# Decay exponents of a chunked scan: small matrix products, or a DMA broadcast and a bias on ScalarE

## The diff under test

The cumulated steps of each head are laid in DRAM as three rows of 128 for each sequence: those of chunk 1, the sum over chunk 1 and into chunk 2, and those of chunk 2. For each pair of heads one DMA broadcasts 1,536 such numbers (6 KB) to all 128 partitions, straight into the buffer `decay`, of which there are four in place of three. On ScalarE `drops` subtracts the row's own cumulated step as a bias of a Relu, in eight small instructions for a pair (four of 128x256, four of 128x128); the biases come with the steps `dt` in a second half of `dtg`. One Exp over 128x1536 follows, where two (128x512, 128x1024) stood. The 6-row matmuls are gone, and with them three PSUM banks; with `ob` they make the four banks `pr`, one for each token tile of the output projection, in which both halves of its contraction accumulate. ScalarE's copy of the first half and VectorE's sum of the two are gone, and VectorE reads the bank where it read `part` in SBUF. In the set-up, eight transposes and two copies make the biases, and four of the gate tiles stay in SBUF and are not stored to DRAM and read back.

```diff
 
-        cs_scr = nc.dram_tensor("cs_scr", [3, 2, NH, 4, P], F32).ap()
-        dt_scr = nc.dram_tensor("dt_scr", [P, G, P], F32).ap()
-        gate_scr = nc.dram_tensor("gate_scr", [T, H], F32).ap()
+        cs_scr = nc.dram_tensor("cs_scr", [2, NH, 2, 3 * P], F32).ap()
+        dt_scr = nc.dram_tensor("dt_scr", [P, G, 2, 2 * P // 2], F32).ap()
+        gate_scr = nc.dram_tensor("gate_scr", [T // 2, H], F32).ap()
...
         pj = [psum(f"pj{i}", [P, H]) for i in range(2)]
-        seg = psum("seg", [P, 3, H])
+        pr = [psum(f"pr{i}", [P, H]) for i in range(4)]
         sc = psum("sc", [P, H])
         tb = psum("tb", [P, H])
-        ob = psum("ob", [P, H])
-        fbank = [[pj[0][:, :], pj[1][:, :]], [seg[:, 0, :], seg[:, 1, :]]]
+        ob = pr[3]
...
             def load_exponents(g, half, n):
-                if isinstance(g, int) and g == half == 0 and n < 2:
-                    sp.wait_ge(S["ones"], 2)
-                    sp.wait_ge(S["rows"], 2)
-                sp.wait_ge(S["segs"], at(g, half, NJ, n - 1))
+                sp.wait_ge(S["y"], at(g, half, NJ, n - NDEC + 1))
                 heads = slice(g * GH + 2 * n, g * GH + 2 * n + 2) if isinstance(g, int) else bass.ds(g * GH + 2 * n, 2)
-                seqs = slice(2 * half, 2 * half + 2)
-                for blk in range(3):
-                    p0 = 32 * blk
-                    nc.sync.dma_start(f32(rowt[n % 2][p0:p0 + 2].rearrange("k h x -> k (h x)")),
-                                      cs_scr[min(blk, 1), :, heads, seqs, :]).then_inc(s_rc[n % 2], 16)
-                    nc.sync.dma_start(f32(colt[n % 2][p0 + 2:p0 + ROWS].rearrange("k b l -> k (b l)")),
-                                      cs_scr[(0, 2, 1)[blk], :, heads, seqs, :]).then_inc(s_rc[n % 2], 16)
+                nc.sync.dma_start(decay[:, n % NDEC].rearrange("p q c -> p (q c)"),
+                                  cs_scr[half, heads].rearrange("h b c -> (h b c)").partition_broadcast(P)
+                                  ).then_inc(s_dec[n % NDEC], 16)
 
             def load_dt(g, half):
                 sp.wait_ge(S["xdt"], at(g, half, NJ, -NJ))
                 gs = slice(g, g + 1) if isinstance(g, int) else bass.ds(g, 1)
-                src = dt_scr[:, gs, half * 64:(half + 1) * 64].rearrange("p o x -> p (o x)")
-                nc.sync.dma_start(dtg[:, half].rearrange("p t h -> p (t h)"), src).then_inc(s_dt[half], 16)
+                sp.wait_ge(S["exp"], at(g, half, NJ, -NJ))
+                src = dt_scr[:, gs, half, :].rearrange("p o x -> p (o x)")
...
             def cumulate():
                 pe.wait_ge(S["dtv"], CS)
                 for i in range(NTT):
...
-                pe.wait_ge(S["tail"], 16 * 6)
                 for b in range(4):
-                    mm = nc.tensor.matmul(seg[:, 2, b * P:(b + 1) * P], dA[:, 2 * b, :], ngt, start=True, stop=True)
+                    both = pr[2][:, b * P:(b + 1) * P]
+                    nc.tensor.matmul(both, dA[:, 2 * b, :], tri3[:, P:2 * P], start=True, stop=False)
+                    mm = nc.tensor.matmul(both, dA[:, 2 * b + 1, :], tri3[:, 0:P], start=False, stop=True)
                 mm.then_inc(S["cs_p"], 1)
+
+                pe.wait_ge(S["cs_c"], 2)
+                for i in range(NTT):
+                    mm = nc.tensor.transpose((sc[:, :], ob[:, :])[i // 4][:, (i % 4) * P:(i % 4 + 1) * P],
+                                             cs_t[:, i // 2, 2 * (i % 2), :], ident)
+                    if i % 4 == 3:
+                        mm.then_inc(S["cs_T"], 1)
...
             def bc_products(g, half):
                 pe.wait_ge(S["silu"], at(g, half, NX, 2))
-                pe.wait_ge(S["exp"], at(g, half, NJ, -1))
+
+                before = (g, 0) if half == 1 else (g - 1, 1)
+                pe.wait_ge(S["acc"], at(*before, 4, 3))
                 for b in range(2):
                     t0 = 2 * b * P
...
-            def exponents(g, half, n):
-
-                if n == NJ - 1 and not is_last(g, half):
-                    pe.wait_ge(S["gm"], at(g, half, 2, 4))
-                if n == 0:
-                    pe.wait_ge(S["gm"], at(g, half, 2, 2))
-                pe.wait_ge(S["exp"], at(g, half, NJ, n))
-                pe.wait_ge(s_rc[n % 2], g * (8 * 96) + 96 * (4 * half + n // 2 + 1))
-                for b in range(2):
-                    for blk in range(3):
-                        rows = slice(32 * blk, 32 * blk + ROWS)
-                        mm = nc.tensor.matmul(
-                            seg[:, blk, b * 2 * P:(b + 1) * 2 * P].rearrange("p (h l) -> p h l", h=2),
-                            colt[n % 2][rows, b, :], rowt[n % 2][rows, :, b * P:(b + 1) * P], start=True, stop=True)
-                mm.then_inc(S["segs"], 1)
 
             def x_turn(g, half, j):
                 pe.wait_ge(S["silu"], at(g, half, NX, j + 3))
...
@@ -661,42 +629,28 @@
                 mm.then_inc(S["msp"], 1)
 
 
+            def out_part(t, pairs):
+                for k in pairs:
+                    mm = product(pr[t][:, :], yT_hi[:, k, t * P:(t + 1) * P], yT_lo[:, k, t * P:(t + 1) * P],
+                                 wo_hi[:, k, :], wo_lo[:, k, :], k == 0, k == NJ - 1)
+                return mm
+
             def out_first(g, half, t):
                 if t == 0:
                     pe.wait_ge(S["ylo"], at(g, half, NJ, 4))
-                    pe.wait_ge(S["pb"], at(g, half, 4, 0))
                     if half == 0:
                         pe.wait_ge(S["ol"], oindex(g, 4))
-                if is_last(g, half):
-                    if t == 1:
-                        pe.wait_ge(S["exp"], at(G, 0, NJ, 0))
-                    out_last(t, range(4))
-                    return
-                pe.wait_ge(S["pa"], at(g, half, 4, t))
-                for k in range(4):
-                    mm = product(ob[:, :], yT_hi[:, k, t * P:(t + 1) * P], yT_lo[:, k, t * P:(t + 1) * P],
-                                 wo_hi[:, k, :], wo_lo[:, k, :], k == 0, k == 3)
-                mm.then_inc(S["o"], 1)
-
-
-            def out_last(t, pairs):
-                for k in pairs:
-                    mm = product(last_bank[t], yT_hi[:, k, t * P:(t + 1) * P], yT_lo[:, k, t * P:(t + 1) * P],
-                                 wo_hi[:, k, :], wo_lo[:, k, :], k == 0, k == NJ - 1)
-                if pairs[-1] == NJ - 1:
-                    mm.then_inc(S["o"], 1)
+                pe.wait_ge(S["acc"], at(g, half, 4, t + 1))
+                if t == 1 and not is_last(g, half):
+                    pe.wait_ge(S["gm"], at(*following(g, half), 2, 2))
+                out_part(t, range(4)).then_inc(S["o"], 1)
 
             def out_second(g, half, t):
                 if t == 0:
                     pe.wait_ge(S["ylo"], at(g, half, NJ, NJ))
-                    pe.wait_ge(S["pa"], at(g, half, 4, 4))
                     if half == 0:
                         pe.wait_ge(S["ol"], oindex(g, NJ))
-                pe.wait_ge(S["pb"], at(g, half, 4, t))
-                for k in range(4, NJ):
-                    mm = product(ob[:, :], yT_hi[:, k, t * P:(t + 1) * P], yT_lo[:, k, t * P:(t + 1) * P],
-                                 wo_hi[:, k, :], wo_lo[:, k, :], k == 4, k == NJ - 1)
-                mm.then_inc(S["o"], 1)
+                out_part(t, range(4, NJ)).then_inc(S["o"], 1)
 
             def out_of_step(g, half, s):
...
@@ -722,18 +676,12 @@
                     x_turn(*pair(g, half, s + 1))
                 if has_pair(g, half, s):
                     scan(g, half, s)
-                if s != 5 and has_pair(g, half, s + 2):
-                    exponents(*pair(g, half, s + 2))
                 if len(mine) > 1:
                     channel_block(g, half, mine[1])
                 if with_out:
                     out_of_step(g, half, s)
-                if s == 5 and has_pair(g, half, s + 2):
-                    exponents(*pair(g, half, s + 2))
 
             for s in range(4, NJ):
...
+            def drops(g, half, n, late):
+                if n == 0 and not late:
+                    act.wait_ge(s_dt[half], 16 * g + 16)
+                if not late:
+                    act.wait_ge(s_dec[n % NDEC], g * (16 * 4) + 16 * (2 * half + n // NDEC + 1))
+                for h in range(2):
+                    for b in range(2):
+                        d = decay[:, n % NDEC, 2 * h + b, 2 * P if late else 0:3 * P if late else 2 * P]
+                        ins = nc.scalar.activation(d, d, ACT.Relu, scale=-1.0,
+                                                   bias=dtg[:, half, 1, 2 * b + late, 2 * n + h:2 * n + h + 1])
+                if late:
+                    ins.then_inc(S["drop"], 1)
+
             def decays(g, half, n):
-                d = decay[:, n % NDEC].rearrange("p q (k l) -> p k q l", k=3)
-                x = seg[:, :, :].rearrange("p k (q l) -> p k q l", q=4)
-                act.wait_ge(S["segs"], at(g, half, NJ, n + 1))
-
```

(98 more changed lines are left out.)

131 lines of the change are left out of this document (55 added, 76 removed).

## The program it belongs to

```python
dA = dt * A                                  # per head, A = -(head + 1)
cs = jnp.cumsum(dA, axis=-1)                 # within a chunk of 128
seg = cs[..., :, None] - cs[..., None, :]
Lmat = jnp.where(tri, jnp.exp(seg), 0.0)
scores = einsum('bclhn,bcshn->bchls', C, B) * Lmat
Ydiag = einsum('bchls,bcshp->bclhp', scores, x * dt)
# the state carried from chunk 1 of a sequence to chunk 2 adds Yoff
y = Ydiag + Yoff + x * D
yg = y * silu(gate)                          # rms norm per group of 1,024 channels
out = (yg * rstd * norm_w) @ out_proj_w.T
```

## Where the time went without the edit

| what | before |
|---|---|
| median of 3 runs | 1723.97 us |
| the profiled execution: its time, and its span | 1722.46 us, 1720.3 us |
| TensorE matmuls busy | 1666.3 us (97%) |
| VectorE busy | 1493.5 us (87%) |
| ScalarE busy | 1024.7 us (60%) |
| GpSimd busy | 925.0 us (54%) |
| chain that ended last, by engine | PE 76%, DVE 15%, issue 6%, ACT 2% |
| DMA: moved, mean rate | 121.39 MB, 71 GB/s |

### One profiled run, no edit

The page is one execution under the profiler, slowest core; times in us unless marked ns, Lnnn a source line. Parts: engine busy times, 40 slices in busy tenths (PEclk is TensorE's granted clock), DMA queues, the critical chain, the costliest instruction groups (busy, mean ns, idle before and its releaser), DMA issues.

```text
span 1720.3 us, 31308 instructions
## 1 busy us (share of the span) xinstructions
PE 1666.3 (97%) x9236; PEld 1306.1 (76%) x9236; DVE 1493.5 (87%) x1729; ACT 1024.7 (60%) x1597; POOL 925.0 (54%) x593
## 2 busy tenths in 40 slices
PE   7699989999999999999999999999999999999998
PEld 5477867777777777777777777777777777777776
DVE  6533698898999899998999899988999899989998
ACT  4233476666665666666666667666666666566662
POOL 2442265555565555555555555555565555556553
PEclk9799999999999999999999999999999999999999
DMA  3332222212221222222221222212222122112223
GB/s 121 110 98 70 76 76 71 65 52 61 78 70 52 61 75 73 59 58 65 73 71 52 65 73 71 64 47 75 75 59 58 59 73 77 51 59 71 76 64 117
DMA packets 73458, 121.39 MB, mean 71 GB/s; under 512 B 12366, under 2 KB 17870, under 8 KB 73252
## 3 DMA queue, kind: packets, MB, share of 16 engines
q1 hardware_dynamic: 72676, 117.92, 23.2%
q10 hardware_dynamic: 576, 1.05, 0.2%
HBM read 112.64 MB, written 6.29 MB: 69 GB/s over the span
## 4 chain that ended last, share of the span: by engine, by line
PE 76%; DVE 15%; issue 6%; ACT 2%; DVEq 0%; DMA 0%; ACTq 0%; SPq 0%
PE pj L477 13%; PE pj L479 13%; PE pj L478 13%; PE sc L647 6%; PE ob L477 6%; PE ob L478 5%; PE ob L479 5%; DVE conv L1267 4%; PE seg L626 3%; PE tb L636 3%; PE sc L651 3%; DVE decay L1295 2%; DVE wo_lo L1331 2%; DVE xc L1281 1%; PE seg L477 1%
## 5 line engine op out<-in xcount | busy, mean ns | idle before, releaser
L1004 POOL TENSOR_TENSOR w_lo<-stg,w_hi 128x512 fp32r<-128x512 f32 x316 | 513.9, 1627 | 428.7 <-ACT w_hi L872 335.7
L477 PE MATMUL pj<-xT_hi,w_hi 128*128 128x512 f32 x1208 | 480.3, 398 | 7.6 <-DVE conv L1267 5.8
L479 PE MATMUL pj<-xT_hi,w_lo 128*128 128x512 f32 x1208 | 471.7, 390 | 0.0
L478 PE MATMUL pj<-xT_lo,w_hi 128*128 128x512 f32 x1208 | 471.6, 390 | 0.0
L1267 DVE SCALAR_TENSOR_TENSOR conv<-pj,par,conv 128x510 f32<-128x510 f32 (+2 forms) x480 | 357.2, 744 | 59.9 <-ACT conv L880 47.7
L1034 POOL TENSOR_TENSOR xc<-xc,thg 128x512 f32<-128x512 f32 x128 | 202.2, 1580 | 260.2 <-DVE xc L1318 260.2
L1295 DVE TENSOR_TENSOR decay<-decay,gm 128x1536 f32<-128x1536 f32 x128 | 282.8, 2209 | 0.0
L477 PEld LDWEIGHTS pj<-xT_hi,w_hi 128*128 128x128 f32 x1208 | 227.1, 188 | 66.3 <-DVE conv L1267 7.9
L479 PEld LDWEIGHTS pj<-xT_hi,w_lo 128*128 128x128 f32 x1208 | 227.1, 188 | 48.9
L478 PEld LDWEIGHTS pj<-xT_lo,w_hi 128*128 128x128 f32 x1208 | 227.2, 188 | 45.0
L1040 POOL TENSOR_TENSOR sqsum<-sqsum,sq 128x512 f32<-128x512 f32 x112 | 174.7, 1559 | 77.9 <-ACT sq L916 77.9
(11 more groups left out here) (181 smaller groups left out, 2296.9 us busy)
## 6 DMA issues: line engine op xcount, KB each, us to landing
stg<-wstream SPq DMA_DIRECT2D x387, 256.0 KB, 2.7
rowt<-cs_scr SPq DMA_DIRECT2D x384, 4.0 KB
colt<-cs_scr SPq DMA_DIRECT2D x384, 4.0 KB
acc<-hid SPq DMA_DIRECT2D x8, 256.0 KB, 4.6
out<-acc SPq DMA_DIRECT2D x8, 256.0 KB, 2.0
gate_scr<-part SPq DMA_DIRECT2D x4, 256.0 KB, 2.0
gate_scr<-part ACTq DMA_DIRECT2D x4, 256.0 KB, 2.0
stg<-hid SPq DMA_DIRECT2D x4, 256.0 KB, 4.8
```

Source lines behind the costliest of these rows:

```text
L477: nc.tensor.matmul(dst, hi_w, hi_x, start=first, stop=False)
L478: nc.tensor.matmul(dst, hi_w, lo_x, start=False, stop=False)
L479: return nc.tensor.matmul(dst, lo_w, hi_x, start=False, stop=last)
L1004: nc.gpsimd.tensor_tensor(w_dest(n, 1), stg[:, s % RING, :], f32(w_dest(n, 0)), ALU.subtract).then_inc(S["wl"], 1)
```

## On the chip

Faster: a run takes 3.9% less time than it did.

The changed kernel takes 1656.44 us (median of 4 runs, 1653.49 to 1658.18) beside 1723.23 us for the kernel before in the same runs: a ratio of 0.9611, 95% interval 0.9599 to 0.9623, or 67 us less. The profiled execution has a span of 1654.5 us (1720.3 us before).

What follows compares the result with a forecast made beforehand. It took TensorE to bound the main loop: 1724 us less 63 us for the matmuls, less a few us of VectorE waits, plus the set-up, gives 1660 us, 8 times in 10 between 1637 and 1692 us.

Steps and rivals of the forecast that it cites:

- TensorE is busy for all of a stretch of the loop: Main loop: TensorE is busy for all of 105 us, so what leaves it shortens the kernel while other engines stay below.
- the worth of the matmuls alone: Six 6-row matmuls of each pair leave TensorE: 56 us over 128 pairs, 69 us with a wait, 63 us booked.
- The length of the visit: The six matmuls of a pair hold TensorE for 0.44 us, from their start to the output projection's.
- The further 0.1 us a pair for a wait: Behind the last scan matmuls, part of a semaphore wait may go too: another 0.1 us a pair, making 69 us.
- VectorE loses a sum of 41 us: Output projection: VectorE no longer sums two halves, 60 x 0.68 = 41 us; a few us of its waits go.
- its final addition is no slower: VectorE's final addition, 1.30 us before the change, reads PSUM and should be no slower.
- it keeps its distance from TensorE: In the shorter step of the main loop VectorE, 92.7 of 105 us busy before, stays below TensorE.
- ScalarE at 4.2 us a pair: ScalarE's work on the decays: 4.2 us a pair from 2.7, some 190 us more, about 70% of span, mostly in gaps.
- The broadcasts: DMA in the loop: 73 GB/s on top of 61, share about 0.46, each asked for more than a step ahead.
- The other way in which the forecast could have failed: Longer ScalarE chain or queued weights delay convolution taps and projection banks 1 us in 128 steps: about 1790 us; slower 0.08.
- The set-up: Ahead of the loop, the transposes and longer sums may cost 2 to 4 us.
- TensorE's term: Gain booked for the matmuls leaving TensorE in the main loop: 63 us, between 56 and 69 us.

## Looking back

### Why the prediction was right in its total and wrong in its parts

The forecast was 1660 us, in a range of 1637 to 1692 us, and the measured time is 1656.44 us. The main cause of the 67 us is two reliefs together, of which neither alone gave the whole. The exponents' matmuls left TensorE (0.44 us a pair), and VectorE lost the adding of the projection's two halves and a part of the time of two other instructions. With only the first, that is, the changed kernel with the two sums put back, the kernel took 1695.5 us, 28 us less than before. With only the second, that is, the changed kernel with two 6-row matmuls ahead of each scan that hold TensorE for 0.43 us, it took 1700.4 us, 23 us less. (Each is measured against the kernel before.) 28 and 23 make 51 us; the last 16 us of the 67 come only with both, for each single relief leaves the other engine in the way. The chain of waits shows it: TensorE had 91% and VectorE 5% of it in the second of these kernels, 45% and 38% in the first.

Point by point:

- TensorE is busy for all of a stretch of the loop, so what leaves it shortens the kernel. This is the step that failed. A TensorE busy 99% of the loop still left VectorE 15% of the chain of the kernel before. The forecast took 56 to 69 us, 63 us in the sum, as the worth of the matmuls alone; with VectorE's two sums left in they were worth 28 us, as TensorE then waited for VectorE: of 1,260 us of the loop it was idle for 32 us, against 8 us in the kernel before. On top of the changed kernel the same 0.43 us cost 44 us of 128 x 0.43 = 55 us, and 0.66 us cost 72 us of 85 us.
- The length of the visit, 0.44 us by the distance of starts, was right, and all of it went. The further 0.1 us a pair for a wait was not a part of it: the distance behind the scan is 0.31 us after and 0.32 us before. The loop became 64 us shorter, 57 us of it by the visits themselves; by the starts in the two traces the rest is mostly in the distances between the matmuls of 512 columns, of which there are as many as before.
- VectorE loses a sum of 41 us, its final addition is no slower, it keeps its distance from TensorE, and all this is worth a few us. The mechanism was right, the worth mis-sized: with the two sums back 39 us were lost, and with the same edit less VectorE's part the time was 1654.3 us. Two sizes were missed. The final addition went from 1.30 to 0.74 us, 33 us in all, which had been put at "no slower". And the multiplication of the decays went from 2209 to 1867 ns, 44 us in all, which wasn't seen.
- ScalarE at 4.2 us a pair, about 190 us more and mostly in gaps: measured 4.4 us a pair, which is 225 us more for the decays, and with the copy of the first half gone (35 us) and smaller differences 174 us more in all (72% of the span), and hidden. With one Relu in place of the eight biased ones it had 177 us less to do and the kernel took 1652.9 us, a difference that the intervals don't resolve.
- The broadcasts, 73 GB/s more and a share of 0.46: measured 135 GB/s in place of 65 and a share of 0.40, with 4.4 us from issue to landing and no wait on them in the loop. The other way in which the forecast could have failed, 1 us of delay in each step, did not come about.
- The set-up, put at 2 to 4 us more, cost nothing that can be seen: the first scan starts 2.3 us earlier, about as much as this start differs between traces of kernels with the same set-up (212.9 and 215.1 us in two traces with the set-up before). VectorE's subtractions for the low parts of the exponents, in the chain there before for three instructions of 0.6 us, are gone.

That the total came out near is luck: the 35 us by which TensorE's term was too high stand against the 39 us of VectorE's relief that it valued at a few.

How much of the 39 us is the sum, the slower addition and the slower multiplication each was not separated by a run; the three are 41, 48 and 48 us of VectorE's busy time. The kernel with the two sums back keeps VectorE busy for 33 us more than the kernel before did, so its 28 us may be less than the exponents alone would have given there. No run puts back the two sums and the matmuls together. The two matmuls put back stand ahead of the scan, on other operands and without the waits of the original ones, so the 23 us are those of a visit of the same length, not of the original exponents beside the four banks: that would take eleven banks where the kernel before has eight (`pj` 2, `seg` 3, `sc`, `tb`, `ob`), and it was not tried.

### What to carry to other kernels

Before the worth of an instruction taken from an engine that is 99% busy is booked in full, look at the chain of waits for the second engine: one with 15% of the chain takes a part of the gain, and in this kernel it took half. A change that relieves both engines of such a pair can be worth more than its parts one by one (67 us here against 28 and 23), so a part that disappoints alone is not yet refuted. The accumulation that stays in its PSUM bank until the end saved twice here: the sum itself, and the collisions with GpSimd of a final addition with both of its large inputs in SBUF.

### What the runs showed of the hardware

The multiplication of the decays has both inputs in SBUF and took 1.74 to 2.86 us for the same shapes, by whether GpSimd was ahead of it. Its durations (min, median and max ns), kernel before and kernel after, and then the timelines of VectorE and of GpSimd in a step of either:

```profile
L1295 DVE TENSOR_TENSOR decay<-decay,gm x128: 1743/2232/2855, 199.7 to 1689.0; 128x1536 f32<-128x1536 f32 x128
```

```profile
L1225 DVE TENSOR_TENSOR decay<-decay,gm x128: 1742/1751/2632, 198.6 to 1623.2; 128x1536 f32<-128x1536 f32 x128
```

```profile
702.80 1.28 POOL L1040 TENSOR_TENSOR sqsum<-sqsum,sq 128x512 f32<-128x512 f32 x1 [0.45 <-ACT sq L916]
702.92 2.78 DVE L1295 TENSOR_TENSOR decay<-decay,gm 128x1536 f32<-128x1536 f32 x1
```

```profile
700.39 1.75 DVE L1225 TENSOR_TENSOR decay<-decay,gm 128x1536 f32<-128x1536 f32 x1
700.95 2.33 POOL L978 TENSOR_TENSOR sqsum<-sqsum,sq 128x512 f32<-128x512 f32 x1 [1.43 <-ACT sq L869]
```

Before, GpSimd's addition started 0.12 us ahead and took its 1.28 us, and VectorE's multiplication took about 1 us more than its 1.75 us. After, VectorE comes first, and GpSimd pays, with 2.33 us. Over the kernel the multiplication's mean fell from 2209 to 1867 ns and that of GpSimd's additions rose from 1559 to 2006 ns (the row of the kernel before, then that of the kernel after):

```profile
L1040 POOL TENSOR_TENSOR sqsum<-sqsum,sq 128x512 f32<-128x512 f32 x112 | 174.7, 1559 | 77.9 <-ACT sq L916 77.9
```

```profile
L978 POOL TENSOR_TENSOR sqsum<-sqsum,sq 128x512 f32<-128x512 f32 x112 | 224.7, 2006 | 114.6 <-ACT sq L869 111.1
```

In the whole traces, the multiplications that began with no GpSimd instruction running took 1.74 to 1.75 us each, 25 of 128 before and 87 after. GpSimd, busy for 58% of the span and not on the chain, can pay. The Trainium skill, "SBUF — State Buffer", Terms, says that VectorE and GpSimd share a pair of ports and that "the loser fully blocks"; the two timelines agree to 0.15 us: the end of the one that was ahead, plus the other's undisturbed time, gives 705.83 us where VectorE ended at 705.70 us, and 703.42 us where GpSimd ended at 703.28 us.

Why VectorE comes first more often after the change has at least two reasons. One is VectorE's own relief, since with the two sums put back the mean was 2241 ns. It isn't just the sum right ahead of the multiplication: in the kernel before, 46 of the 60 multiplications behind a sum took over 1.8 us, and 43 of the other 68, and in the changed kernel 24 of all 128. The other is ScalarE: with one Relu in place of the eight the mean was 2055 ns with VectorE's instructions unchanged. Four of the eight stand ahead of the square that GpSimd adds, so they make GpSimd late; that this is the way is read from the order in the code and was not tested by itself.

The final addition shows the same collision. Its durations, from SBUF in the kernel before and from PSUM in the kernel after:

```profile
L1349 DVE SCALAR_TENSOR_TENSOR acc<-part,rstd,acc x60: 739/1773/1796, 342.8 to 1692.5; 128x512 f32<-128x512 f32 x60
```

```profile
L1274 DVE SCALAR_TENSOR_TENSOR acc<-pr,rstd,acc x60: 736/739/748, 323.9 to 1619.1; 128x512 f32<-128x512 f32 x60
```

From SBUF it took 0.74 us in the 28 cases in which GpSimd was not running at its start, and 1.76 to 1.80 us in the 32 in which it was; from PSUM it took 0.74 to 0.75 us in all 60, in 46 of them with GpSimd running. So reading SBUF is not slower here, and 1.30 us is the mean of two groups, at 0.74 and at about 1.78 us.

The exponents' visit to TensorE was as long with two matmuls (0.43 us) as with six in three groups of rows (0.44 us), and four in one group took 0.66 us: 0.11 us for each further one in the same group, which leaves, as an estimate, 0.32 us for a visit with one matmul. The Trainium skill, "TensorE: Matmul & The Clock Gate", Part 3, says that matmuls in different row groups run concurrently; the 0.43 and 0.44 us agree, and in the trace of the kernel before the three of a step that lie in different groups start within 7 ns of each other. "TensorEngine Tiling (Array Packing)" in the Trainium skill, Key Properties, says that a change of the tiling mode drains TensorE; a visit that costs 0.32 us where a further matmul costs 0.11 us fits that, but no run here has the same matmuls without such a change.
